# Moving the row maxima of the adjacency from the first attention into the first projection

## The diff under test

All 32 maxima of 128 rows are now taken in the projection: in each of its 8 blocks VectorE takes four of 128x4096, out of four buffers that SyncE refills in a loop. At the end TensorE transposes the 128x32 tile of maxima, VectorE copies it and one store writes all of it to DRAM. The attention loses its ring of row buffers, its 112 chunk maxima with the seven reductions that joined them, and the seven stores of `amax`; the broadcast load of `am` stays, now issued together with that of `R`. The store of a finished block of x1 and the load of x move from load step 13 to 9. The loop over the blocks of the projection now rolls all but the last one, where it also kept the first one apart. `load_r` below has swallowed `load_am`.

```diff
@@ -85,9 +86,9 @@
         tp = [pb(f"a_tp{i}", [P, QB]) for i in range(2)]
         vp = [pb(f"a_vp{i}", [P, F]) for i in range(SUB)]
         stp = pb("a_stp", [2 * H, QB])
-        small = pb("a_small", [P, 2, P])
+        small = pb("a_small", [P, 3, P])
         tq = small[:, 0, 0:SUB * 2 * H].rearrange("p (s k) -> p s k", s=SUB)
-        setup = small[:, 1, 0:KC * 2 * H]
+        setup, amp = small[:, 1, 0:KC * 2 * H], small[0:NT, 2, :]
 
         s_passed = sem("waits_passed")
         s_w = sem("w_in")
@@ -117,6 +118,8 @@
         s_vp = sem("v_psum")
         s_v = sem("v_done")
         s_vw = sem("v_weighted")
+        s_amp = sem("amax_transposed")
+        s_am = sem("amax_row")
         s_amout = sem("amax_stored")
 
         block = ctx.enter_context(nc.Block())
@@ -130,11 +133,14 @@
             sp.dma_start(pj[:, :, :], DR["proj"].rearrange("(c p) n -> p c n", p=P)).then_inc(s_w, 16)
             sp.dma_start(bcol[:, :], DR["bcol"]).then_inc(s_w, 16)
             sp.dma_start(bias[:, :], DR["b"].partition_broadcast(P)).then_inc(s_w, 16)
-            for s in range(SUB):
-                sp.dma_start(rows[s][:, :], DR["adj"][s * P:(s + 1) * P, :]).then_inc(s_row[s], 16)
-            sp.wait_ge(s_rank, SUB)
-            sp.dma_start(DR["amax"][0:QB].rearrange("(t p) -> p t", p=P), T["amax"][:, 0:SUB],
-                         allow_slow_non_contiguous=True).then_inc(s_amout, 16)
+            sp.sem_inc(s_rank, SUB)
+            with sp.Fori(0, NB) as g:
+                for s in range(SUB):
+
+                    sp.wait_ge(s_rank, g * SUB + (s + 1))
+                    sp.dma_start(rows[s][:, :], DR["adj"][bass.ds(g * QB + s * P, P), :]).then_inc(s_row[s], 16)
+            sp.wait_ge(s_am, 1)
+            sp.dma_start(DR["amax"].rearrange("(t p) -> t p", p=P), am_row[:, :]).then_inc(s_amout, 16)
             sp.wait_ge(s_amout, 16)
 
         def load_x(pool, g):
@@ -145,9 +151,8 @@
 
         def in_blocks(eng, body):
 
-            body(0, False)
-            with eng.Fori(0, NB - 2) as i:
-                body(i + 1, False)
+            with eng.Fori(0, NB - 1) as g:
+                body(g, False)
             body(NB - 1, True)
 
         @block.gpsimd
@@ -206,9 +211,8 @@
 
             def rank(g, s):
 
-                if isinstance(g, int) and g == 0:
-                    dve.wait_ge(s_row[s], 16)
-                    nc.vector.reduce_max(T["amax"][:, s:s + 1], rows[s][:, :], AX.X).then_inc(s_rank, 1)
+                dve.wait_ge(s_row[s], g * 16 + 16)
+                nc.vector.reduce_max(T["amax"][:, bass.ds(g * SUB + s, 1)], rows[s][:, :], AX.X).then_inc(s_rank, 1)
 
             def store_v(g, s):
                 dve.wait_ge(s_vp, g * SUB + (s + 1))
@@ -254,6 +258,8 @@
                 rank(g, 3)
 
             in_blocks(dve, body)
+            dve.wait_ge(s_amp, 1)
+            nc.vector.tensor_copy(am_row[:, :], amp).then_inc(s_am, 1)
 
         @block.scalar
         def _(act):
@@ -359,6 +365,9 @@
 
             in_blocks(pe, body)
 
+            pe.wait_ge(s_rank, SUB + NT)
+            nc.tensor.transpose(amp, T["amax"][:, :], T["identf"][:, :]).then_inc(s_amp, 1)
+
 
 def layer0_attention(nc, T, DR):
 
@@ -371,11 +380,7 @@
     HV = H - LIFTED
     SHIFT_AHEAD = 3
     BANKS = HP + 1
-    COPY_STEP, STORE_LOAD = 1, 13
-    CW = N // 4
-    CHUNKS = SUB * N // CW
-    ROW_RING = 4
-    FIRST_RANK, FIRST_LOAD, AMAX_LOAD = 4, 10, 14
+    COPY_STEP, STORE_LOAD = 1, 9
     TURN_STEPS = (3, 5, 7, 9, 11)
     FIN_LAG = 2
 
@@ -400,8 +405,6 @@
         rden = sb("b_rden", [P, SUB, HP, 2])
         o = sb("b_o", [P, 2, SUB, P])
         xg = sb("b_xg", [P, SUB, F])
-        rows = sb("b_rows", [P, ROW_RING, CW])
-        part = sb("b_part", [P, SUB, N // CW])
 
         acc = [pb(f"b_acc{i}", [P, QB]) for i in range(HP)]
         den = pb("b_den", [P, QB])
@@ -429,10 +432,6 @@
         s_o = sem("o_scaled")
         s_fin = sem("x1_part_done")
         s_x = sem("x_in")
-        s_row = [sem(f"row_in{i}") for i in range(ROW_RING)]
-        s_rank = sem("chunk_ranked")
-        s_amax = sem("rows_ranked")
-        s_amout = sem("amax_stored")
         s_out = sem("x1_stored")
 
         block = ctx.enter_context(nc.Block())
@@ -447,23 +446,8 @@
 
         @block.sync
         def _(sp):
-            def load_am(nb, par):
+            def load_r(nb, par):
                 sp.dma_start(am[:, par, :], DR["amax"][bass.ds(nb * QB, QB)].partition_broadcast(P)).then_inc(s_am[par], 16)
-
-            def load_rows(nb, ci):
-                s, c = divmod(ci, N // CW)
-                src = DR["adj"][bass.ds(nb * QB + s * P, P), c * CW:(c + 1) * CW]
-                sp.dma_start(rows[:, ci % ROW_RING, :], src).then_inc(s_row[ci % ROW_RING], 16)
-
-            def store_amax(nb):
-
-                wait_apart(sp, s_amax, nb + 1, s_passed)
-                sp.dma_start(DR["amax"][bass.ds(nb * QB + QB, QB)].rearrange("(t p) -> p t", p=P),
-                             T["amax"][:, bass.ds(nb * SUB + SUB, SUB)],
-                             allow_slow_non_contiguous=True).then_inc(s_amout, 16)
-                wait_apart(sp, s_amout, nb * 16 + 16, s_passed)
-
-            def load_r(nb, par):
                 for h in range(H):
                     sp.dma_start(R[:, par, h, :], DR["r"][h, bass.ds(nb * QB, QB)].partition_broadcast(P)).then_inc(s_R[par], 16)
 
@@ -477,7 +461,6 @@
                 sp.dma_start(DR["x1"][bass.ds(nb * QB, QB), :].rearrange("(s p) f -> p s f", p=P), xg[:, :, :]).then_inc(s_out, 16)
                 wait_apart(sp, s_out, nb * 16 + 16, s_passed)
 
-            load_am(0, 0)
             load_r(0, 0)
 
             def body(nb, half, par, first, last):
@@ -490,21 +473,10 @@
                     if k == STAGES and not last:
                         if not first:
 
+                            wait_apart(sp, s_sub, nb * NT, s_passed)
                             wait_apart(sp, s_P, nb * (NT * HV), s_passed)
                             wait_apart(sp, s_gap, nb * (NT * LIFTED), s_passed)
                         load_r(nb + 1, 1 - par)
-                    for ci in range(2 * k - FIRST_LOAD, 2 * k - FIRST_LOAD + 2):
-                        if not last and 0 <= ci < CHUNKS:
-                            if not (first and ci < ROW_RING):
-
-                                wait_apart(sp, s_rank, nb * CHUNKS + (ci - ROW_RING + 1), s_passed)
-                            load_rows(nb + 1, ci)
-                    if k == AMAX_LOAD and not last:
-                        store_amax(nb)
-                        if not first:
-
-                            wait_apart(sp, s_sub, nb * NT, s_passed)
-                        load_am(nb + 1, 1 - par)
                     if k == STORE_LOAD:
                         if not first:
                             store(nb - 1)
@@ -630,15 +602,6 @@
                                         turned[:, :].rearrange("p (s x d) -> p s x d", s=SUB, x=2),
                                         rden[:, :, hp, :].unsqueeze(3).to_broadcast([P, SUB, 2, D]), ALU.mult).then_inc(s_o, 1)
 
-            def rank_chunk(nb, ci):
-
-                s, c = divmod(ci, N // CW)
-                dve.wait_ge(s_row[ci % ROW_RING], nb * (16 * CHUNKS // ROW_RING) + 16 * (ci // ROW_RING + 1))
-                nc.vector.reduce_max(part[:, s, c:c + 1], rows[:, ci % ROW_RING, :], AX.X).then_inc(s_rank, 1)
-                if ci == CHUNKS - 1:
-                    dve.wait_ge(s_rank, nb * CHUNKS + CHUNKS)
-                    nc.vector.reduce_max(T["amax"][:, bass.ds(nb * SUB + SUB, SUB)], part[:, :, :], AX.X).then_inc(s_amax, 1)
-
             def body(nb, half, par, first, last):
                 for m in range(NT):
                     if m == 0:
@@ -651,8 +614,6 @@
                         nc.vector.scalar_tensor_tensor(out=PT[:, m % P_STEPS, h, :], in0=R[:, par, h, :],
                                                        scalar=T["u"][:, m, h:h + 1], in1=A[m % A_RING][:, :],
                                                        op0=ALU.max, op1=ALU.mult).then_inc(s_P, 1)
-                    if not last and FIRST_RANK <= m < FIRST_RANK + CHUNKS:
-                        rank_chunk(nb, m - FIRST_RANK)
                     if not first and m - FIN_LAG in TURN_STEPS:
                         finish(nb - 1, TURN_STEPS.index(m - FIN_LAG))
```

More of the change, by code:

```diff
@@ L80, in layer0_project @@
         r_sb = sb("a_r", [H, QB])
+        am_row = sb("a_am_row", [NT, P])
         tc = sb("a_tc", [P, SUB, H])
```

## What the kernel has to compute

```python
h = jnp.maximum(_layernorm(x, axis=-1), 0.0)
data1 = (h @ W.T + b).reshape(N, H, D)
src = jnp.einsum('nhd,xhd->nh', data1, src_proj)
trg = jnp.einsum('nhd,xhd->nh', data1, trg_proj)
e = src.T[:, :, None] + trg.T[:, None, :]
e = jnp.where(e >= 0, e, 0.01 * e)
e = e + connectivity[None, :, :]          # connectivity is adj
scores = jax.nn.softmax(e, axis=-1)
x = x + jnp.einsum('hnm,hmd->hnd', scores, ...)
# layer 1: attention with keys and queries, masked by adj, then x = x + its output
```

## The kernel as it stood

| | us |
|---|---|
| median of 3 runs | 5127.05 (5125.13 to 5131.21) |
| the profiled execution's own time | 5127.05 |
| its span | 5125.3 |
| projection of the first layer | 0 to about 209 |
| first-layer attention | about 209 to 1680 |
| granted clock of TensorE, whole span | 0.97 |
| granted clock from 50 to 77 us | 0.75 |
| VectorE busy, 950 to 1131 us (an attention block) | 170.91 of 181 |
| TensorE busy in the same stretch | 180.12 of 181 |

### Its profile

How to read it: one execution, slowest core, us unless ns; L and a number is a source line. 1 busy time by engine, 2 the same in 40 slices (tenths; PEclk the granted TensorE clock), 3 DMA queues, 4 the chain that set the end, 5 groups by cost and what they waited for, 6 DMA issues and landing times.

```text
span 5125.3 us, 131082 instructions
## 1 busy us (share of the span) xinstructions
PE 4664.2 (91%) x44392; PEld 2285.7 (45%) x44904; DVE 3353.0 (65%) x7077; ACT 3174.3 (62%) x5848; POOL 3117.5 (61%) x2697
## 2 busy tenths in 40 slices
PE   6699999999999696798998998998998998998998
PEld 3222222222222343355555555555555555555554
DVE  4499999989988333657556456456466465565564
ACT  3344444444444232587787787787787777777776
POOL 2344444444444100387787687687787787787786
PEclk9899999999999898899999999999999999999999
DMA  3334334333421334334234234233333333334232
GB/s 131 97 109 129 117 99 143 118 106 122 125 72 50 111 112 135 91 88 124 61 86 121 69 82 118 72 87 113 83 79 109 88 85 104 82 94 105 69 103 79
DMA packets 338360, 508.81 MB, mean 99 GB/s; under 512 B 29008, under 2 KB 213328, under 8 KB 328720
## 3 DMA queue, kind: packets, MB, share of 16 engines
q1 hardware_dynamic: 332432, 483.17, 33.5%
q0 software_dynamic: 5120, 16.78, 1.1%
q10 hardware_dynamic: 128, 0.13, 0.0%
HBM read 457.76 MB, written 42.22 MB: 98 GB/s over the span
## 4 chain that ended last, share of the span: by engine, by line
POOL 36%; issue 17%; PE 6%; ACT 1%; POOLq 1%; DVE 0%; DMA 0%; SPq 0%; ACTq 0%; DVEq 0%; another core or an unknown queue 0%
POOL d_PL L1237 36%; PE d_gd L1463 1%; PE d_sc L1487 1%; PE d_sc L1488 1%; PE d_sc L1489 1%; PE d_misc L1531 1%; POOLq L1236 1%; PE d_acc L1506 0%; PE d_acc L1508 0%; PE d_acc L1516 0%; ACT d_PH L1293 0%; PE d_misc L1480 0%; DVE d_junk L1349 0%; DMA d_KA<-scratch_kl 0%; ACT d_PF L1289 0%
## 5 line engine op out<-in xcount | busy, mean ns | idle before, releaser
L1237 POOL TENSOR_TENSOR d_PL<-d_PF,d_PH 128x512 f16<-128x512 f32 x2048 | 2359.4, 1174 | 797.7 <-ACT d_PH L1293 793.2
L1349 DVE CUSTOM_DVE_ANT_0 d_junk<-d_gd,d_MR 128x512 bf16<-128x512 f32 x2112 | 1444.2, 690 | 937.0 <-PE d_gd L1463 851.9
L1289 ACT ACTIVATE d_PF<-d_sc 128x512 f32<-128x512 f32 x2048 | 1230.3, 601 | 657.7 <-PE d_sc L1489 349.1
L651 DVE SCALAR_TENSOR_TENSOR b_P<-b_R,u,b_A 128x512 f32<-128x512 f32 x1792 | 1200.7, 749 | 120.5 <-ACT b_A L574 77.0
L1293 ACT ACTIVATE d_PH<-d_sc 128x512 f16<-128x512 f32 x2048 | 1230.8, 601 | 0.0
L690 PE MATMUL b_acc<-b_P,V 128*64 128x512 f32 x4096 | 960.5, 604 | 37.7 <-DVE b_P L651 36.1
L1463 PE MATMUL d_gd<-d_KA,d_QA 128*128 128x512 f16 x2112 | 816.3, 387 | 162.0 <-DVE d_gm L1349 87.1
L1487 PE MATMUL d_sc<-d_QA,d_KA 128*128 128x512 f16 x2048 | 786.9, 384 | 71.8 <-ACT d_PH L1293 26.5
L1488 PE MATMUL d_sc<-d_QL,d_KB 128*128 128x512 f16 x2048 | 784.0, 383 | 0.0
L545 POOL TENSOR_TENSOR b_P<-b_G,b_AS 128x512 f32<-128x512 f32 x256 | 328.4, 1283 | 733.0 <-PE b_den L697 668.4
L1508 PE MATMUL d_acc<-d_V,d_PH 128*128 128x64 f16 x8192 | 646.0, 194 | 0.0
(11 more groups left out here) (123 smaller groups left out, 3778.2 us busy)
## 6 DMA issues: line engine op xcount, KB each, us to landing
d_stage<-in_adj SPq DMA_DIRECT2D x144, 512.0 KB, 4.0
d_V<-scratch_v SPq DMA_DIRECT2D x131, 520.0 KB, 4.3
b_stage<-in_adjT SPq DMA_DIRECT2D x128, 512.0 KB, 3.6
b_rows<-in_adj SPq DMA_DIRECT2D x112, 512.0 KB, 5.7
d_KA<-scratch_kh SPq DMA_DIRECT2D x66, 512.0 KB, 8.1
d_KA<-scratch_kl SPq DMA_DIRECT2D x66, 512.0 KB, 9.9
d_KB<-scratch_kh SPq DMA_DIRECT2D x264, 128.0 KB, 2.9
b_R<-scratch_r SPq DMA_DIRECT2D x64, 256.0 KB, 8.3
```

The source lines that it names most:

```text
L651: nc.vector.scalar_tensor_tensor(out=PT[:, m % P_STEPS, h, :], in0=R[:, par, h, :], scalar=T["u"][:, m, h:h + 1], in1=A[m % A_RING][:, :], ...
L1237: eng.tensor_tensor(PL[:, t % H_RING, :], PF[:, t % F_RING, :], PH[:, t % H_RING, :], ALU.subtract).then_inc(s_lowp if by_pool(t) else s_l ...
L1289: nc.scalar.activation(PF[:, t % F_RING, :], sc[t % 2][:, :], ACT.Exp, scale=EXP_SCALE)
L1349: nc.vector.tensor_tensor_reduce(out=junk[:, gi % 2, :], in0=gd[gi % 2][:, :], in1=MR[:, s, c * QB:(c + 1) * QB], scale=1.0, scalar=-3.0e3 ...
```

## Measured

The kernel now needs 1.1% more time.

| | before | after |
|---|---|---|
| median, us | 5129.13 (5125.13 to 5132.15) | 5179.08 (5173.75 to 5200.55) |
| ratio | | 1.0106, 95% interval 1.0077 to 1.0136 |
| span of the profiled execution, us | 5125.3 | 5200.2 |
| end of the first projection, us from the start | 208.9 | 277.4 |
| last block of the first attention, its accumulators done, us | 1673.65 | 1729.90 |

The changed kernel is 50 us slower. Its executions lie apart: three took 5173.8 to 5179.6 us, one 5200.6 us, and the profiled one, which the median leaves out, 5201.9 us. The span of the profiled one lies 74.9 us above that of before, 56.3 us of it up to the end of the first attention, and 18.6 us in what follows, whose code is the same. So what is read from this trace is read stage by stage. The end of the projection is taken as VectorE's first operation of the attention.

The account below looks back on a forecast made before the run. The prediction took TensorE to bound the first attention and VectorE's in-order maxima to lengthen the projection: 5127 + 56 - 18 = 5165 us, plus some 5 us for risks, gave 5170 us, range 5146 to 5200 us.

Parts of the forecast that it names:

- The attention is bounded by TensorE, so removing its 112 maxima gives back about 18 us.: First-layer attention: maxima, 137 us of VectorE, cost about 2.6 us in each of seven blocks; removal returns about 18 us.
- VectorE bounds the new projection, and its waits absorb part of the maxima.: First projection: 28 maxima of 4.41 us fill VectorE's waits, in order; with the last block's end, about +56 us.
- A block would take 28 us, of which 26.9 us are work and 1 us waits.: Projection period: 9.3 + 17.6 us of VectorE work plus about 1 us waits, against 20.06 us; six periods add about 44 us.
- A lower clock of TensorE as a risk of 10 to 30 us.: Projection: a granted clock of 0.75 would stretch matmuls VectorE waits for, adding 10 to 30 us.
- DMA isn't the limit.: Projection: 8.4 MB of rows and 1 MB of x in 28 us, about 335 GB/s against 429 GB/s; little room.
- The rival of an attention that returns all 137 us: First attention bounded by VectorE returns all 137 us while projection adds 56 us: 5046 us; chance of faster 0.04.
- the allowance of 5 us for risks: Projection: some 5 us added to the 5165 us sum for DMA and a lower TensorE clock.

## Review

### Why the prediction was right: the cost in the projection, and the one step that was short

The main cause of the measured +50 us (5179.1 against 5129.1 us) is that the 28 added row maxima, 4.41 us each, stand in VectorE's in-order stream of the first projection, where they end up on the path: the projection ends 68.6 us later (277.4 against 208.9 us). With the projection changed and the attention left as it was, the kernel took 5197.4 us, against 5130.6 us for the kernel before. The maxima also keep TensorE waiting, and its granted clock fell from 1.00 to 0.50; with TensorE kept busy the projection ended 14.7 us earlier. The attention gives back 12 to 18 us.

1. *The attention is bounded by TensorE, so removing its 112 maxima gives back about 18 us.* Right in the mechanism. A block went from 179.5 to 177.1 us, the length that the block without maxima had in the kernel before. Its step of 5.41 us is TensorE's; VectorE needs 4.70 us and waits 0.71 us. With a maximum VectorE's step had been 5.73 us, so it was the slower engine in the sixteen steps of 32 that had one, and only the block as a whole was TensorE's. The size is known less well: 2.4 us in each of seven blocks make 17 us, the medians (only the projection changed, against the whole change) give 18 us, and the traces of before and after 12.3 us. The difference lies in two blocks of each trace that are longer, at a granted clock of 0.98 to 0.99: 183.7 and 184.6 us before, 185.5 and 182.5 us after, which together gained 0.3 us.

2. *VectorE bounds the new projection, and its waits absorb part of the maxima.* Right, with TensorE's slow stretches as a part of its waits (point 4). With the old attention behind both, a projection that takes the maxima again and again from rows already loaded cost as much as one with all the loads (5199.6 and 5197.4 us), while DMA fell from about 300 GB/s to 28 to 42. With the loads kept and the maxima cut to 64 of 4096 columns, 29 us went.

3. *A block would take 28 us, of which 26.9 us are work and 1 us waits.* This term was too small, and by its waits. A block took 30.1 us on average, so six periods added 55.0 us and not 44; with 2.9 us up to the second block and 10.7 us at the end the projection cost 68.6 us, not 56. The work was a little less than the forecast's, 25.8 us a block (77.48 us in three), as an operation right behind another adds less than it lasts (4.33 of 4.41 us for a maximum); the waits were 4.7 us instead of 1. In one block VectorE waited 1.10 and 1.90 us for V products and 1.24 and 0.16 us for hT. The old period was taken as 20.06 us, while the six of them took 21.0 us on average (125.9 us in all), so a block of 28 us would have added 42 us and not 44.

4. *A lower clock of TensorE as a risk of 10 to 30 us.* It happened, in every block, and is the miss of point 3; the sum had allowed 5 us for it and the loads together. The forecast saw a clock that might stretch the matmuls, but not that the maxima themselves would lower it. The second maximum of a block delays the layer norm, and TensorE waits 3.25 us for h; in this pause its granted clock fell to 0.50, the level of 1.2 GHz. Then VectorE takes its two maxima of 8.74 us, for which TensorE waits 5.49 us. The clock is still at 0.50 behind that, and the twelve matmuls of 16 outputs take 5.29 us instead of 2.76 us. With matmuls that nothing reads put into both pauses, the clock was 1.00 and the period 27.05 us in four of six periods, and 0.89 and 0.94 with 29.7 and 28.6 us in the other two; the projection ended 14.7 us earlier. The mean of these six periods, 27.8 us, comes to the 28 us of the forecast. The Trainium skill, TensorE: Matmul & The Clock Gate, section "Wait — 56ns, not 53.3ns?", gives 426.7 ns for one of back-to-back matmuls of 512 columns at 1.2 GHz and 215.7 ns at 2.4 GHz; the trace agrees within 4% and 7%, with 441 ns (5.29 us by 12) and 230 ns (2.76 us by 12).

5. *DMA isn't the limit.* Right for this kernel, by the run without the loads. But the loads are closer behind than the sum of bytes says. 335 GB/s against 429 GB/s looked like room, yet with the loads kept and the maxima cut short a block still took 27 to 28 us. There x landed in 12.6 us instead of 3.2 us beside the loads of 2 MB, and its statistics waited 2.4 to 2.8 us for each of four loads; TensorE's clock was low there too (0.81), and the shares of the two aren't separated. In the changed kernel x landed in 5.2 us, and its statistics waited for none of it.

6. *The rival of an attention that returns all 137 us* is refuted: the kernel with the old attention behind the new projection would have taken about 5316 us, and took 5197.4.

The forecast of 5170 us was 9 us under the measured 5179.1 us: the projection was sized 13 us too small, and the allowance of 5 us for risks took up part of that. That it came so close is partly luck: two of five executions of the changed kernel took over 5200 us.

In VectorE's terms, the Trainium skill, VectorE: DVE Perf Modes, section The TRN2 errata, gives 58 cycles and one for each element at 0.96 GHz; for 4096 elements that is an estimate of 4.33 us. It adds that a single operation measured about 150 cycles in place of the 58, which makes an estimate of 4.42 us. The trace shows both: a maximum lasted 4.41 us, and the second of two in a row added 4.33 us. Four maxima of 1024 columns took 4.9 us (1.23 us each), and VectorE's busy time over the whole kernel went only from 3353.0 to 3350.0 us: the change moves work, from a stage in which another engine sets the pace into one in which this work sets it itself.

### What to carry to other kernels

Work on an engine that is 94% busy may cost almost nothing if another engine paces the stage: a block that happens to lack this work, here the last one, tells its price (2.4 us a block, not 19.6). Before such work is moved into an engine's idle time elsewhere, add it to that engine's own work in one period: the period can't become shorter than that sum, and here some 26 us of work stood against a period of 20 us. Then ask whom the long operation keeps waiting. Here it was TensorE, whose granted clock fell to 0.50, and whose slower results VectorE then waited for.

### What the runs showed of the hardware

In the changed kernel's projection, between 94 and 125 us, the granted clock of TensorE fell from 1.00 to 0.50 while it waited 3.25 us for its input, stayed there through eight transposes and a wait of 5.49 us, and came back to 1.00 only within the V products, 9 us behind such a wait (0.50 from 94.10 to 103.00 us, 0.92 from there to 108.00 us). With matmuls in both pauses, which left waits of 0.66 and 1.62 us, it was 1.00 in four of six blocks; this was worth 3.5 us in a block of 30.6. And loads of 256 KB on one queue landed in a median of 3.2 us alone, in 5.2 us in the changed kernel, and in 12.6 us where the loads of 2 MB on another queue followed each other faster.
